# A transformer layer in fp32: weight magnitudes summed in batch seven, offsets' products in fp32r, ternary clip on VectorE

### What is the reference?

```python
def reference(X, Wq, Wk, Wv, Wo, ln1_g, ln1_b, w1, b1, ln2_g, ln2_b, w2, b2):
    # X (8, 512, 256); Wq (256, 1024); Wk, Wv (256, 256); Wo (1024, 256); w1 (1024, 256); w2 (256, 1024)
    x = X + attention(layernorm(X))        # 16 heads of 64, 4 key/value heads, causal window 64 + 4 sinks
    return x + ffn(layernorm(x))

def ternary_quant(w):
    scale = 1.0 / clip(mean(abs(w)), 1e-05)
    return clip(round(w * scale), -1.0, 1.0) / scale

def ffn(x):
    h = layer_norm(x, ln1_g, ln1_b)
    h = einsum('bsd,hd->bsh', h, ternary_quant(w1)) + b1
    h = gelu(h, approximate=False)
    h = layer_norm(h, ln2_g, ln2_b)
    return einsum('bsh,dh->bsd', h, ternary_quant(w2)) + b2
```

### What was edited?

The seventh batch (LATE) is taken out of the hardware loop and stands as code of its own, and the loop has five passes. The magnitude sums and both jobs S move from the first batch to the seventh, in the same rounds. The jobs B no longer multiply in fp32: VectorE splits the offsets into two fp32r parts in round 5 of the last batch, and each product is two fp32r matmuls. The clip of the ternary weights moves from GpSimd to VectorE, right behind the rounding, with a wait for it.

```diff
@@ -96,8 +96,8 @@
         scale1 = sb("scale1", [P, NT])
         x_stats = sb("x_stats", [P, NQ, 6])
         x_moments = sb("x_moments", [P, NQ, 2])
-        lnb1 = sb("lnb1", [P, KD])
-        lnb2 = sb("lnb2", [P, KF])
+        lnb = sb("lnb", [P, KD + KF])
+        lnb_hi, lnb_lo = (sb(f"lnb_{s}", [P, KD + KF], F32R) for s in ("hi", "lo"))
 
         mask_causal = sb("mask_causal", [P, 2, 66])
         mask_first = sb("mask_first", [P, 2, P])
@@ -309,12 +310,12 @@
 
         ACT_JOBS = [j for j in ORDER if j[0] == "Q" and j[1] not in (3, 7) or j[0] == "T"]
         JOBS, HIS = sum(j[2] < 2 for j in ORDER), sum(j[2] < 2 for j in HI_ORDER)
-        PREV_JOBS, NEXT_JOBS, LAST_JOBS, FIRST_JOBS = (sum(j[2] == r for j in ORDER) for r in (-1, 1, 3, 5))
+        PREV_JOBS, NEXT_JOBS, LAST_JOBS, LATE_JOBS = (sum(j[2] == r for j in ORDER) for r in (-1, 1, 3, 5))
         NEXT_HIS = sum(j[2] == 1 for j in HI_ORDER)
         assert JOBS % JOB_BANKS == 0
 
-        PRE, FIRST, MID, LAST, DRAIN = range(5)
-        ON = {-1: (MID, LAST, DRAIN), 0: (FIRST, MID, LAST), 1: (PRE, FIRST, MID), 3: (LAST,), 5: (FIRST,)}
+        PRE, FIRST, MID, LATE, LAST, DRAIN = range(6)
+        ON = {-1: (MID, LATE, LAST, DRAIN), 0: (FIRST, MID, LATE, LAST), 1: (PRE, FIRST, MID, LATE), 3: (LAST,), 5: (LATE,)}
 
         def has(phase, rel):
             return phase in ON[rel]
@@ -336,7 +337,7 @@
             if phase == DRAIN:
                 return JOB_BANKS * (jobs_in(JOB_BANKS - 1) + AFTER_JOBS.index(job)) + JOB_BANKS - 1 - B * JOBS
             n = (PRE_ORDER if phase == PRE else [j for j in ORDER if has(phase, j[2])]).index(job)
-            return n + (JOBS if phase == PRE else NEXT_JOBS if phase == FIRST else FIRST_JOBS - PREV_JOBS + NEXT_JOBS)
+            return n + (JOBS if phase == PRE else NEXT_JOBS - (PREV_JOBS if phase != FIRST else 0) + (LATE_JOBS if phase == LAST else 0))
 
         def jobs_made(phase, b, job):
 
@@ -384,8 +385,9 @@
             if after_pre:
                 after_pre()
             body(FIRST, (0, 0))
-            with nc.Fori(0, B - 2, engines=[eng.engine], hint_back_edge=hint) as r:
+            with nc.Fori(0, B - 3, engines=[eng.engine], hint_back_edge=hint) as r:
                 body(MID, (r, 1))
+            body(LATE, (0, B - 2))
             body(LAST, (0, B - 1))
             drain()
 
@@ -529,12 +531,6 @@
                 pool.wait_ge(f_pow_in, at(b, 1, 0))
                 pool.tensor_tensor(f_r1[:, tiles], f_var[:, tiles], neg_half[:, 0:NQ], ALU.pow).then_inc(f_pow_out, 1)
 
-            def clip_ternary(part):
-                i, h = divmod(part, 2)
-                raw = w_raw[i][:, h * KF * D // 2:(h + 1) * KF * D // 2]
-                pool.wait_ge(rounded, part + 1)
-                pool.tensor_scalar(raw, raw, ROUND + 1.0, ROUND - 1.0, ALU.min, ALU.max).then_inc(tern_ready, 1)
-
             def lay_out_keys(phase, b, blocks, pair, when):
 
                 if blocks.start == 0:
@@ -573,8 +569,6 @@
                         power(b)
                     if has(phase, -1) and d == MOMENT_ROUND:
                         scale_power(b)
-                    if phase == LAST and d in TERN_ROUNDS:
-                        clip_ternary(TERN_ROUNDS.index(d))
 
             def drain():
                 pool.wait_ge(gain_loaded[1], 16)
@@ -714,7 +708,7 @@
                         weight_hi_part(2)
                         for part in range(4):
                             weight_hi_part(3, part)
-                    if phase == FIRST and d in SUM_ROUNDS:
+                    if phase == LATE and d in SUM_ROUNDS:
                         abs_sums(SUM_ROUNDS.index(d))
 
             def transposed_hi(n, t):
@@ -811,6 +805,8 @@
                 i, h = divmod(part, 2)
                 raw = w_raw[i][:, h * KF * D // 2:(h + 1) * KF * D // 2]
                 dve.tensor_scalar(raw, raw, wscale[:, i:i + 1], ROUND, ALU.mult, ALU.add).then_inc(rounded, 1)
+                dve.wait_ge(rounded, part + 1)
+                dve.tensor_scalar(raw, raw, ROUND + 1.0, ROUND - 1.0, ALU.min, ALU.max).then_inc(tern_ready, 1)
 
             def lo_part(phase, b, job):
                 kind, i, _ = job
@@ -1002,9 +998,15 @@
                         weight_lo_part(1, 1)
                         weight_lo_part(3, 0)
                         weight_lo_part(3, 1)
+                    if phase == LAST and d == 5:
+                        dve.wait_ge(v_loaded, 32)
+                        dve.tensor_copy(lnb_hi[:, :], lnb[:, :]).then_inc(lnb_ready, 1)
+                        dve.wait_ge(lnb_ready, 1)
+                        dve.tensor_tensor(lnb_lo[:, :], lnb[:, :], lnb_hi[:, :].bitcast(F32), ALU.subtract)\
+                           .then_inc(lnb_ready, 1)
                     if phase == FIRST and d in WO_ROUNDS:
                         weight_lo_part(3, 2 + WO_ROUNDS.index(d))
-                    if phase == FIRST and d == SUM_ROUNDS[-1] + 1:
+                    if phase == LATE and d == SUM_ROUNDS[-1] + 1:
                         dve.wait_ge(abs_read, 4)
                         dve.tensor_tensor(wsum[:, :], abs_sum[:, :, 0], abs_sum[:, :, 1], ALU.add).then_inc(sums_ready, 1)
                     if phase == LAST and d in TERN_ROUNDS:
@@ -1131,6 +1133,14 @@
                     pe.transpose(ps_pt[:, 0, 0:P], ident[:, :], ident[:, :])
 
             keep_busy(36)
+
+            def ternary_matmul(dst, terms, first=True, final=True):
+
+                n = len(terms)
+                for i, (a_hi, a_lo, w) in enumerate(terms):
+                    pe.matmul(dst, a_hi, w, start=(first and i == 0), stop=False)
+                    last = pe.matmul(dst, a_lo, w, start=False, stop=(final and i == n - 1))
+                return last
 
             def split_matmul(dst, terms):
                 n = len(terms)
@@ -1238,14 +1248,16 @@
                             src = w_raw[1][:, d * HID + k * P:d * HID + (k + 1) * P]
                         last = pe.transpose(ps[:, n * P:(n + 1) * P], src, ident[:, :])
                 elif kind == "B":
-                    pe.wait_ge(v_loaded, 32)
+                    pe.wait_ge(lnb_ready, 2)
                     pe.wait_ge(*job_done(phase, b, "T", 7 if i >= 2 else 3))
 
-                    lnb, cols = (lnb2, slice(0, D)) if i >= 2 else (lnb1, slice(512 * i, 512 * i + 512))
-                    w, rows = (t2T, range((i - 2) * KF // 2, (i - 1) * KF // 2)) if i >= 2 else (t1T, range(KD))
-                    for k in rows:
-                        last = pe.matmul(ps[:, 0:cols.stop - cols.start], lnb[:, k:k + 1].to_broadcast([P, P]),
-                                         w[:, k, cols].bitcast(F32), start=(k == rows.start), stop=(k == rows.stop - 1))
+                    if i >= 2:
+                        first, ks, w, cols = KD, range((i - 2) * KF // 2, (i - 1) * KF // 2), t2T, slice(0, D)
+                    else:
+                        first, ks, w, cols = 0, range(KD), t1T, slice(512 * i, 512 * i + 512)
+                    last = ternary_matmul(ps[:, 0:cols.stop - cols.start],
+                                          [(*(s[:, first + k:first + k + 1].to_broadcast([P, P]) for s in (lnb_hi, lnb_lo)),
+                                            w[:, k, cols]) for k in ks])
                 else:
                     pair, tile = divmod(i, NQ)
                     last_unit = STEPS * when + PAIR * pair + LAST_WRITER[tile]
@@ -1271,14 +1283,6 @@
                     if phase == PRE and d == 4:
                         keep_busy(10)
 
-            def ternary_matmul(dst, terms, first=True, final=True):
-
-                n = len(terms)
-                for i, (a_hi, a_lo, w) in enumerate(terms):
-                    pe.matmul(dst, a_hi, w, start=(first and i == 0), stop=False)
-                    last = pe.matmul(dst, a_lo, w, start=False, stop=(final and i == n - 1))
-                return last
-
             def transposed(n, t):
                 if active(n, t):
                     pe.wait_ge(hn_ready, n * 4 + (t + 1))
```

More of the change, by code:

```diff
@@ L205, in layer_kernel @@
         tern_ready = sem("tern_ready")
+        lnb_ready = sem("lnb_ready")
         dve_chain = sem("dve_chain")
@@ L326, in jobs_of @@
             return PRE_AT.get(d, []) if phase == PRE else [j for j in JOBS_AT[d] if has(phase, j[2])]
-        RING_JOBS = B * JOBS + FIRST_JOBS + LAST_JOBS - PREV_JOBS
+        RING_JOBS = B * JOBS + LATE_JOBS + LAST_JOBS - PREV_JOBS
         AFTER, AFTER_JOBS = (0, B), [j for j in ORDER if j[2] == -1]
@@ L354, in late_jobs_before @@
                 return [(phase, b, j) for j in jobs_of(phase, d - 1)[1:]]
-            before = {PRE: None, FIRST: PRE, MID: MID, LAST: MID, DRAIN: LAST}[phase]
+            before = {PRE: None, FIRST: PRE, MID: MID, LATE: MID, LAST: LATE, DRAIN: LAST}[phase]
             return [(before, (b[0], b[1] - 1), j) for j in jobs_of(before, ROUNDS - 1)[1:]] if before is not None else []
@@ L375, in job_done @@
             if job[2] == 1:
```

(6 more changed lines are left out.)

### What does the profiler show before the change?

One profiled execution on the slowest core, in us unless ns is written; L12 is line 12 of the kernel. 1 busy time (PEld: TensorE's weight loads), 2 busy tenths in 40 slices (PEclk: granted clock), 3 DMA queues, 4 the chain that ended last, 5 costly groups with the idle time before them and its releaser, 6 DMA issues.

```text
span 646.6 us, 16958 instructions
## 1 busy us (share of the span) xinstructions
PE 620.7 (96%) x4906; PEld 523.7 (81%) x4906; DVE 471.2 (73%) x2313; ACT 503.0 (78%) x1621; POOL 307.8 (48%) x350
## 2 busy tenths in 40 slices
PE   7889999999999999999999999989998999999997
PEld 6767888788787878878788887878677999999886
DVE  7576778668757766875776677566667888888984
ACT  3698776876877787687778678668777999999894
POOL 2252433525344253443424334344336878778774
PEclk9989999999999999999999999999999999999999
DMA  7624001001001000100100010013000000000001
GB/s 204 202 77 137 7 23 31 0 9 46 1 5 29 20 0 11 44 0 5 33 17 0 17 37 0 5 34 93 1 2 2 33 24 32 24 24 32 24 25 43
DMA packets 23602, 21.88 MB, mean 34 GB/s; under 512 B 4928, under 2 KB 22800, under 8 KB 23568
## 3 DMA queue, kind: packets, MB, share of 16 engines
q1 hardware_dynamic: 22752, 19.90, 10.2%
q10 hardware_dynamic: 816, 1.57, 0.6%
HBM read 10.23 MB, written 4.19 MB: 22 GB/s over the span
## 4 chain that ended last, share of the span: by engine, by line
PE 42%; ACT 18%; POOL 15%; issue 13%; DVE 10%; DVEq 1%; POOLq 0%; ACTq 0%
ACT probs L665 13%; POOL q L589 8%; PE ps_job L1138 8%; PE ps_job L1140 7%; PE ps_job L1139 7%; PE ps_y L1187 6%; PE ps_score L1157 5%; PE ps_pt L1168 5%; POOL probs L591 4%; DVE xn L923 2%; POOL scale L595 2%; ACT y_hi L687 2%; DVE probs L883 1%; ACT pt L681 1%; DVE stats L907 1%
## 5 line engine op out<-in xcount | busy, mean ns | idle before, releaser
L665 ACT ACTIVATE probs<-probs,neg_max 120x128 f32<-120x128 f32 (+3 forms) x544 | 206.9, 383 | 109.2 <-DVE neg_max L883 108.9
L562 POOL TENSOR_TENSOR probs<-probs,row_rec 120x512 f32<-120x512 f32 (+1 forms) x144 | 135.0, 958 | 274.6 <-DVE row_rec L894 274.6
L665 ACT ACTIVATION_READ_ACCUMULATOR probs<-probs,neg_max 120x1 f32 (+2 forms) x544 | 102.7, 189 | 0.0
L883 DVE CUSTOM_DVE_ANT_0 probs<-ps_score,mask_block 120x128 f32<-120x128 f32 (+1 forms) x416 | 92.5, 280 | 9.1 <-issue 8.9
L589 POOL TENSOR_TENSOR q<-w_raw,gain 128x1024 f32<-128x1024 f32 x32 | 76.8, 2399 | 36.8 <-ACT w_raw L731 36.8
L1187 PE MATMUL ps_y<-pt,v_all 128*64 128x240 f32 (+3 forms) x576 | 71.3, 368 | 11.3 <-ACT pt L681 5.6
L1138 PE MATMUL ps_job<-wo_hi,y_hi 128*128 128x256 f32 x256 | 77.8, 304 | 0.3 <-DVE x_all L860 0.3
L1157 PE MATMUL ps_score<-kb,q 64*120 64x128 f32 (+3 forms) x1088 | 77.6, 281 | 0.3 <-DVE q L832 0.3
L1157 PEld LDWEIGHTS ps_score<-kb,q 64*120 64x120 f32 (+2 forms) x1088 | 64.3, 180 | 15.4 <-issue 9.9
L1139 PE MATMUL ps_job<-wo_lo,y_hi 128*128 128x256 f32 x256 | 71.6, 280 | 0.0
L1140 PE MATMUL ps_job<-wo_hi,y_lo 128*128 128x256 f32 x256 | 71.5, 279 | 0.0
(11 more groups left out here) (146 smaller groups left out, 1500.7 us busy)
## 6 DMA issues: line engine op xcount, KB each, us to landing
x_all<-in_L_attn_X_dram SPq DMA_DIRECT2D x8, 512.0 KB, 3.6
out_dram<-pt SPq DMA_DIRECT2D x32, 128.0 KB, 1.7
w_raw<-in_L_ffn_w_dram SPq DMA_DIRECT2D x2, 1024.0 KB, 7.3
v_all<-v_st SPq DMA_DIRECT2D x16, 112.0 KB
st_wq<-in_L_attn_Wq_dram ACTq DMA_DIRECT2D x1, 1024.0 KB, 6.6
st_wo<-in_L_attn_Wo_dram SPq DMA_DIRECT2D x4, 256.0 KB, 4.6
v_all<-v_st SPq DMA_DIRECT2D x16, 64.0 KB
v_all<-v_all SPq DMA_DIRECT2D x56, 4.0 KB
```

The costliest lines, as they stand in the source:

```text
L562: pool.tensor_tensor(p, p, row_rec[0:un.rows, un.slot, 0:2 * un.groups].unsqueeze(2) .to_broadcast([un.rows, 2 * un.groups, un.keys]), ALU ...
L665: last = act.activation(p, p, ACT.Exp, scale=-1.0, bias=neg_max[0:un.rows, un.slot, 2 * r + g:2 * r + g + 1], accum_out=row_sum[0:un.rows, ...
L883: last = dve.tensor_tensor_reduce(probs[0:un.rows, u // 2 % 3, un.slot, group, 0:un.keys], ps_score[g][0:un.rows, col:col + un.keys], mask ...
```

### How fast was the old version?

| | |
|---|---|
| median of 3 runs | 650.17 us (649.23 to 650.61) |
| profiled execution: time, and its span | 648.44 us, 646.6 us |
| PE busy | 620.7 us (96%) |
| VectorE busy | 471.2 us (73%) |
| ScalarE busy | 503.0 us (78%) |
| GpSimd busy | 307.8 us (48%) |
| chain that ended last | PE 42%; ACT 18%; POOL 15%; issue 13%; DVE 10% |
| start of the power of the variances (L524), once a batch | 34.86, 91.57, 147.50, 203.44, 259.37, 315.32, 371.26 us |
| rounding of a half weight on DVE (L813), x4, min/median/max | 702/1054/1407 ns |
| its clip on POOL (L536), x4, min/median/max | 1042/1043/1045 ns |
| magnitude sum of a half weight on ACT (L627), x4, 1024 columns | 1047/1050/1052 ns |

### What did the forecast say?

Several engines were taken to set the pace in turn. Products -1.8, first batch -1.7, seventh +1.2, clips +1.5, split +0.3 gave -0.5; ternary weights ready sooner, 0.3 more: 650.2 to 649.4 us, 8 in 10 between 647.0 and 652.0.

### What happened to the run time?

Change in run time: +0.55%.

| | before | after |
|---|---|---|
| median of 11 runs | 650.07 us (648.73 to 651.51) | 653.14 us (652.15 to 656.95) |
| profiled execution: time, and its span | 648.44 us, 646.6 us | 653.14 us, 651.3 us |
| PE busy | 620.7 us | 620.7 us |
| VectorE busy | 471.2 us | 477.4 us |
| GpSimd busy | 307.8 us | 305.5 us |

The ratio is 1.0055, with a 95% interval of 1.0043 to 1.0067: 3.1 us slower by the medians and 3.6 us by the ratio, where 0.8 us faster was forecast.

The account below looks back on a forecast made before the run.

Parts of the forecast that it names:

- Clips: On VectorE each clip adds 0.7 to 1.4 us in four rounds of the last batch; 1.5 us charged.
- Split of the offsets: Splitting the offsets on VectorE in the last batch adds 0.3 us.
- Products: Last batch: fp32r products of the offsets take 2.3 us off the chain, of which 1.8 us stay.
- the forecast's own price: Last batch: an fp32r pass over 512 columns takes 0.23 us, so w1's two products fall from 3.44 to 1.9 us.
- First batch: Taking the magnitude sums and what follows them out of the first batch gives 1.7 us.
- Seventh batch: Four sums of 1.04 us mostly fit ScalarE's waits there; with the scalar chain on VectorE, 1.2 us charged.
- The way to the other side: Last batch: four clips land whole on the chain at 1.4 us each, 5.6 us for 1.5, ending at 653.5 us.

### Why was the prediction wrong?

**The main cause.** The change gives VectorE instructions to run just while GpSimd normalises the probabilities, and they stand between VectorE's reciprocals and the masks that ScalarE's exponentials wait for. With the clip alone moved to VectorE the kernel took 651.97 us beside 650.6; with the clip back on GpSimd and all else changed it took 651.59 instead of 653.14. With the fp32r products and the split alone the next exponentials fell back by 1.10 us against the kernel before; once the split's two instructions stood ahead of the reciprocals, by 0.01 us. So the clips cost 1.4 to 2.1 us (the kernel before was at 650.6 and 650.07 beside the second pair, hence the 2.1) and the place of the split 1.1, together most of the 3.1 us that the change lost. The other effects about cancel: three small SBUF tensors alone cost 1.5 us (651.64 beside 650.15), and a kernel with the same tensors and the moved sums took 650.23 us beside 650.6, so the moved sums are worth about 1.9. Clips, split, tensors and sums so add up to between 2.1 and 2.8 us; the rest is within the scatter of medians that each have about 1 us to either side. Of the 3.9 us between the forecast and the measured time, the products' gain that did not come is 1.8, the tensors 1.5 and the split 0.8.

In the two traces, whose last tiles are 4.65 us apart, the difference is made up so: first batch -1.77, second to sixth +0.77, the seventh and the start of the eighth +0.50, rounds 1 to 5 of the eighth with the clips +2.48, round 5 with the split +1.10, rounds 6 to 8 -0.01, from there to the first tile +0.74, and the tiles +0.84.

**Clips: charged 1.5 us, measured 1.4 to 2.1.** The size was about right. Three of four clips took 1.41 us and delayed the next exponentials by that when the clip alone was moved (1.44, 1.31 and 1.47 us); the fourth, of 1.00 us, was hidden, and nearly 2 us came back in the round behind them, which before had waited for PE. In the whole change the second of the three counts for less, as 0.83 of its 1.29 us were also lost with the clip on GpSimd.

**Split of the offsets: charged 0.3 us, measured 1.1.** This is the first term that failed. Its two instructions take 0.33 us together where GpSimd is idle, which is what was charged, and no row stood behind the charge; in their place behind the reciprocals they waited for GpSimd's normalisation, 0.88 and 0.96 us for 0.16 and 0.17. The kernel before had the warning in its own trace: the addition of the sums, on 2 columns, took 0.91 us of the chain.

**Products: forecast 1.8 us faster, measured 0.** This is the second, and the larger. With them and the early split the kernel took 651.59 us, and 651.64 with the fp32 products and the same tensors. The chain that ended last ran through the products in rounds 6 and 8, and the forecast took 1.8 of the 2.3 us saved there for the end. But from round 6 to 7 the exponentials needed 9.15 us before and 9.14 after, though the two products of w1 were 1.5 us shorter by the forecast's own price: VectorE's work (moments, centred rows, biases, masks) filled that round, and the saved time became PE's idle 1.56 us. A chain that follows the last releaser shows one path, and a second one of nearly the same length lay beside it. Behind round 8 the product of w2 did give something, and the clock took it back. From round 8 to the first tile the kernel before needs 5.79 us; the change with the clip on GpSimd, at full clock there, needs 5.17; and the three other kernels with fp32r products, where the granted clock was half for 3.4 us, need 6.52 or 6.53.

**First batch: forecast 1.7 us faster, measured 1.77** in the trace of the whole change and 2.0 with the sums alone. This held, though the 1.77 is in part luck: with the clip on GpSimd the same first batch gained only 0.80 us, and first batches with the sums still in them differ by up to 1.1 us from trace to trace.

**Seventh batch: charged 1.2 us.** With the sums alone the lead of 1.30 us at its start had become a lag of 0.17 us at round 6 of the last batch: 1.5 us. That was nearly right. Taking the batch out of the loop also moved a stall of VectorE's from the last batch (2.62 us) into the seventh (2.21 us), in which the engine waited for nothing that the profile shows; it moved and didn't double.

**The tensors: not in the sum at all.** Swapping two small tensors for three, with nothing written to two of them, cost 1.5 us (1.0014 to 1.0040); at a mean clock of 0.997 or more the runs took 650.1 to 651.0 us beside 648.6 to 650.0. Four tiles in the middle of the feed-forward loop take 19.42 us for 19.31, in every kernel with these tensors and in neither without; that is 0.8 us. The rest isn't settled: batches 2 to 6 also grew, by 0.58 us, but with the clip alone, without the tensors, they grew by 0.39. Another 1.0 us in that trace arises in rounds 3 and 4 of the first batch, and another kernel with the tensors (products and split) has nothing of it, so it isn't shown to be theirs. That it is the place of the later tensors in SBUF is an inference, as the experiment shows only that the tensors' presence does it.

**The way to the other side** was named (the clips land whole, 653.5 us) and the time was near it, but not that way: the clips cost 1.4 to 2.1 us and not 5.6, and the rest came from the terms above.

The Trainium skill, "SBUF — State Buffer", section "Who interferes with whom", says that VectorE and GpSimd share one pair of ports as an exclusive lock, which a `tensor_scalar` or a cast in a two-port mode, or an instruction with two SBUF inputs beside a GpSimd one that reads SBUF, must take. The traces agree with it: the rounding took 0.70 us where it came 0.16 us ahead of GpSimd and 1.40 where it came behind; the cast took 0.16 us with GpSimd idle and 0.88 beside it, and then both instructions of the split ended within 0.02 us of the end of a GpSimd instruction. The lock itself shows in no trace.

### What carries over to other kernels?

Price a small VectorE instruction by what GpSimd does at that moment, not by its columns: the same cast of 10 columns took 0.16 us ahead of the instruction that sets GpSimd going and 0.88 us behind it. Before counting a saving on the chain, look at how long the whole round took between two starts of the next engine, and whether another engine fills it. When a change adds a buffer, time the buffer alone.

### What did the runs show that was not expected?

PE's granted clock falls to half for one or two stretches in all eight traces, and where it falls decides what it costs. In the kernel after it fell behind PE's 2.44 us of idle time; the windows show 0.51 of full speed, 1.2 GHz, and matmuls of 256 columns took 0.41 us in it for 0.28.

```profile
core 0: us, PE busy (x) PEld busy (x) DVE busy (x) ACT busy (x) POOL busy (x), PEclk, DMA share, GB/s
460.00:472.00 12.00, 7.48 (x74) 5.88 (x72) 8.58 (x42) 7.20 (x29) 4.43 (x5) 1.00 0.00 0
472.00:475.40 3.40, 3.40 (x17) 3.31 (x16) 1.75 (x17) 2.68 (x13) 0.79 (x1) 0.51 0.00 0
475.40:480.00 4.60, 4.60 (x33) 3.51 (x31) 3.01 (x9) 2.87 (x6) 1.49 (x2) 0.99 0.02 4
```

The lag grew by 0.74 us between round 8 of the last batch (469.65 and 472.72) and the first tile. The change with the clip back on GpSimd has the same wait of PE's, 2.45 us, and kept the full clock behind it:

```profile
core 0: us, PE busy (x) PEld busy (x) DVE busy (x) ACT busy (x) POOL busy (x), PEclk, DMA share, GB/s
471.80:475.20 3.40, 3.40 (x31) 3.36 (x30) 2.36 (x18) 2.73 (x14) 0.73 (x1) 1.00 0.00 0
```

There the lag shrank by 0.62 us over the same stretch. So the faster products leave PE idle, and whether the clock then falls makes a difference of about 1.35 us. With the products and the late split alone there were two such stretches, and the first cost 1.47 us. In the kernel before the one stretch lay in the first batch, at 41 to 46 us. Of 28 runs of the kernel before, those with a mean clock of 1.0 took 649.1 to 649.7 us and those with 0.992 took 651.8 to 652.2. This goes with much of the scatter, and of the difference between 653.34 and 651.59 us it may hold some tenths: all seven runs behind the first had a mean clock of 0.995 or less, and six of seven behind the second. The Trainium skill, "TensorE: Matmul & The Clock Gate", section "What's actually happening", tells of a gate with only these two speeds that follows PE's recent activity. The traces agree on the two speeds, with 0.50 to 0.51 in the low stretches and 0.99 to 1.00 beside them; as the same wait of 2.44 or 2.45 us was followed by the low clock in three traces and not in a fourth, they do not show what sets it off.
